# The normalised two-layer stage keeps its first product in 32-bit form and makes its second from unsplit values

## The chip, the cores and the metric

The kernel runs on one core of one Trainium2 chip. The metric is the device time of one execution in microseconds (us), the median of three runs; lower is better. Besides TensorE (PE, with its weight loads listed as PEld), VectorE (DVE), ScalarE (ACT), GpSimd (POOL) and SyncE (SP) work side by side, each from its own in-order instruction queue.

## The reference, cut to what matters

Four graph layers follow each other on a residual stream `x` of 16 blocks of 512 x 128. The third is the one the change is in; the fourth begins with its result.

```python
h = jnp.maximum(_layernorm(x, axis=-1), 0.0)
x = x + _L2_gnn_ref(h, adj, ...)
...
    agg = jnp.einsum('nm,bmd->bnd', A_hat, features)
    x = agg.reshape(-1, d)                                 # 16*512 rows, d = 128
    h = jax.nn.relu(_batchnorm(x @ W1.T + b1, g1, be1))    # 256 wide
    out = h @ W2.T + b2                                    # 128 wide
    out = _batchnorm(out, g2, be2)
...
def _batchnorm(x, gamma, beta):
    mu = jnp.mean(x, axis=0)
    var = jnp.var(x, axis=0)
    return (x - mu) * jax.lax.rsqrt(var + EPS) * gamma + beta
```

Both normalisations take their mean and variance over all 16 x 512 rows, so neither can be applied to any block before the product of all blocks is there.

## The kernel before, in words

The program is written by hand: each engine has a block of code, and semaphores tie the engines together. `pipeline(eng, start, unroll, lags, step)` runs a step function for j = 0 to 15 and some steps more; inside a step, `st.has(k)` works on block j - k, so one step touches several blocks, each at another stage of its way. The order inside a step function is the order of that engine's queue.

A product "of split values" has each operand as the sum of a high and a low part in the rounded 32-bit type (F32R). `product` (lines 305 to 309) issues three matmuls: high by high, high by low, low by high. Unsplit operands in plain 32-bit floats are used elsewhere in the program, as in the attention of the second and the fourth layer (line 681).

The third layer runs in two passes over the 16 blocks.

Pass A is `l2_step` on each engine (PE line 731 on, ACT 993 on, DVE 1385 on). Step j does: DVE the row statistics of block j (line 263); POOL their scaling (`ln_scale`, lines 268 to 292); ACT the normalised rows of block j-1 (`ln_apply`, line 300); DVE their split into `Nh`, `Nl` (1398, 1400); PE the aggregate of block j-2, 12 matmuls with the normalised adjacency; ACT and DVE the split of the aggregate into the two column arrays `Ch`, `Cl` (1001, 1405), which hold all 16 blocks; PE the first product z of block j-3, 2 halves of 3 matmuls; DVE the statistics of z straight from PSUM (`bn_stats`, line 1412). z itself is not kept.

Between the passes DVE turns the statistics into a scale and a bias (1448, 1437 to 1444), with one power on POOL (494).

Pass B is `l2b_step` (PE 764 on, ACT 1013 on, DVE 1453 on). Step j makes z of block j a second time from `Ch`, `Cl` (6 matmuls), ACT applies scale, bias and the relu from PSUM into `RZ` (1020, two instructions a block), DVE splits `RZ` into `Rh`, `Rl` (1459, 1461), PE makes the second product from the split values (6 matmuls, lines 773 to 782), ACT copies its high part into `Ch` (1026), DVE takes its statistics and the low part into `Cl` (1467, 1469). A second set of parameters follows (1473, POOL 502, 1442 to 1444).

The fourth layer, `att_step`, starts with POOL adding `Ch` and `Cl` into `OS` (line 510), ACT normalising that into `HT` (1056) and PE transposing it (524).

Of the kernel before, what the change touches and what calls it, by code (L numbers as in the profile page):

```python
# [16 lines left out]
F32 = mybir.dt.float32  # L17
F32R = mybir.dt.float32r
# [66 lines left out]
def program(nc, x, adj, Wg0, bg0, Wg1, bg1, Wih, Whh, bih, bhh, gat_W, gat_a,  # L85
            W1, b1, g1, be1, W2, b2, g2, be2, Wqkv, Wo, out):
    ctx = ExitStack()
    with ctx:
# [13 lines left out]
        Ch = sb("col_hi", [P, NB, T], F32R)  # L102
        Cl = sb("col_lo", [P, NB, T], F32R)
# [9 lines left out]
        bn_wh = sb("bn_wh", [P, 4, P], F32R)  # L113
        bn_wl = sb("bn_wl", [P, 4, P], F32R)
# [70 lines left out]
        Rh, Rl = carve(SR, 2048, 2, HALVES, T), carve(SR, 4096, 2, HALVES, T)  # L185
# [33 lines left out]
        OS = carve(SF, 2048, T)  # L219
# [93 lines left out]


# [26 lines left out]
        att = attention_events("att", "bn_in col t1 x_new t2 nt_hi nt w_hi w_split proj qt_hi qt sc u bias exp pt_mm "  # L341
# [114 lines left out]
        def _(pool):  # L456
# [62 lines left out]
        def _(pe):  # L519
# [212 lines left out]
            def l2_step(st):  # L732
# [31 lines left out]
            def l2b_step(st):  # L764
                if st.has(0):
                    b, r = st.b(0), st.ring(0, 2)
                    if st.from_(0, 2):
                        pe.wait_ge(l2_relu, b - 1)
                    for h in range(HALVES):
                        mm = product(pe, bank[2 * r + h][:, :], (bn_wh[:, h, :], bn_wl[:, h, :]),  # L770
                                     (colb(Ch, b), colb(Cl, b)))
                    mm.then_inc(l2_z2, 1)
                if st.has(1):
                    b, r = st.b(1), st.ring(1, 2)
                    pe.wait_ge(l2_r_split, b + 1)
                    if st.from_(1, 2):
                        pe.wait_ge(l2_o_split, b - 1)
                    for h in range(HALVES):
                        mm = product(pe, bank[4 + r][:, :], (bn_wh[:, 2 + h, :], bn_wl[:, 2 + h, :]),
                                     (Rh[:, r, h, :], Rl[:, r, h, :]), h == 0, h == HALVES - 1)  # L780
                    mm.then_inc(l2_o, 1)
            pe.wait_ge(l2_zstats, NB)
            pipeline(pe, 4, 2, 1, l2b_step)
# [40 lines left out]
            pe.wait_ge(l2_o_split, NB)  # L824
# [4 lines left out]
        def _(act):  # L829
# [6 lines left out]
            def prepare(groups):  # L836
                for g in groups:
# [6 lines left out]
                    elif kind == "bnw":  # L844
                        i = act.activation(bn_wh[:, :, :].rearrange("p a b -> p (a b)"), bk, ACT.Copy)
# [147 lines left out]
            def l2_step(st):  # L993
# [19 lines left out]
            def l2b_step(st):  # L1013
                if st.has(0):
                    b, r = st.b(0), st.ring(0, 2)
                    act.wait_ge(l2_z2, b + 1)
                    if st.from_(0, 2):
                        act.wait_ge(l2_r_split, b - 1)
                    for h in range(HALVES):
                        i = act.activation(RZ[:, r, h, :], bank[2 * r + h][:, :], ACT.Relu, bias=bbi[:, h:h + 1],  # L1020
                                           scale=bsc[:, h:h + 1])
                    i.then_inc(l2_relu, 1)
                if st.has(1):
                    b, r = st.b(1), st.ring(1, 2)
                    act.wait_ge(l2_o, b + 1)
                    act.activation(colb(Ch, b), bank[4 + r][:, :], ACT.Copy).then_inc(l2_o_hi, 1)
            act.wait_ge(bn_ready, 1)
            pipeline(act, 4, 2, 1, l2b_step)
# [3 lines left out]
            def att_step(st):  # L1032
# [30 lines left out]
            act.wait_ge(l2_o_split, NB)  # L1063
# [490 lines left out]
```

## Time and profile before

| what | value |
|---|---|
| median of 3 runs | 924.62 us (922.53 to 926.37) |
| the profiled execution | 922.63 us |
| its span, first to last instruction | 920.9 us |
| mean granted TensorE clock | 0.959 of full speed |
| busy: PE, DVE, ACT, POOL | 803.4, 695.5, 585.1, 260.7 us |
| chain that ended last, by engine | PE 57%, DVE 16%, ACT 12%, issue 10%, POOL 4% |

Busy time is a mean over stages with different limits, so the stages are read apart: pass A lies between about 614 and 692 us of the span, the parameters up to 696.7, pass B up to 754.3, the second parameters up to 759.6, and the fourth layer after that.

### The profile page before, as it was taken

What the parts mean: (1) busy time and instruction counts of PE and PEld (TensorE: products, weight loads), DVE (VectorE), ACT (ScalarE), POOL (GpSimd) and SP (SyncE); (2) the same over time, 40 slices, a digit from 0 to 9 for tenths busy, and PEclk for the clock granted to TensorE, in tenths of its full rate; (3) what the DMA queues carried; (4) which work ended last, traced back from release to release, by engine and by line L of the source; (5) the groups of instructions that cost most, each with busy time, mean ns of one, the idle gap of its engine ahead of it and who ended that gap; (6) DMA issues with size and microseconds to landing.
All of it is one profiled execution on the core that took longest, in us unless ns stands there. A gap on an engine that the chain in (4) does not pass through costs nothing.

```text
span 920.9 us, 14598 instructions
## 1 busy us (share of the span) xinstructions
PE 803.4 (87%) x3980; PEld 634.3 (69%) x3980; DVE 695.5 (76%) x1853; ACT 585.1 (64%) x1209; POOL 260.7 (28%) x753
## 2 busy tenths in 40 slices
PE   3999997889999999996699999988887865999996
PEld 3888876667779998775466666666765643777774
DVE  4688865697777777777779899877766984877874
ACT  4365533797676667653688998864443644877773
POOL 4444410000000000002645445145640005544420
PEclk9899999999999999998579999999998996999999
DMA  8400000000000000000000000001000000001101
GB/s 231 113 0 0 0 1 1 0 1 0 1 0 2 0 1 1 0 1 1 0 1 1 1 1 0 1 1 46 0 1 0 0 0 1 19 29 36 35 23 47
DMA packets 21452, 13.73 MB, mean 15 GB/s; under 512 B 749, under 2 KB 19866, under 8 KB 21402
## 3 DMA queue, kind: packets, MB, share of 16 engines
q1 hardware_dynamic: 21402, 13.13, 5.0%
q8 instruction: 23, 0.38, 0.2%
q14 instruction: 27, 0.22, 0.1%
HBM read 8.94 MB, written 4.19 MB: 14 GB/s over the span
## 4 chain that ended last, share of the span: by engine, by line
PE 57%; DVE 16%; ACT 12%; issue 10%; POOL 4%; DMA 1%; DVEq 1%; ACTq 0%; SPq 0%; POOLq 0%
PE bank L307 14%; PE bank L309 13%; PE bank L308 13%; PE bank L681 7%; PE bank L524 5%; ACT scratch_f L901 3%; PE bank L687 3%; DVE scratch_f L1246 2%; ACT scratch_f L300 2%; ACT scratch_f L910 1%; ACT scratch_f L1056 1%; DVE x_stream L1311 1%; DVE ln_stats L263 1%; POOL ln_root L286 1%; DVE scratch_r L1461 1%
## 5 line engine op out<-in xcount | busy, mean ns | idle before, releaser
L901 ACT ACTIVATE scratch_f<-bank,lstm_bias 128x512 f32<-128x512 f32 (+1 forms) x252 | 147.3, 639 | 25.2 <-PE bank L309 18.6
L524 PE MATMUL bank<-ident,scratch_f 128*128 128x128 f32 x720 | 108.8, 290 | 50.6 <-ACT scratch_f L1056 17.7
L300 ACT ACTIVATE scratch_f<-x_stream,ln_bias,ln_rstd 128x128 f32 (+1 forms) x256 | 104.9, 483 | 58.4 <-POOL ln_bias L292 58.4
L524 PEld LDWEIGHTS bank<-ident,scratch_f 128*128 128x128 f32 x720 | 85.9, 148 | 73.3 <-issue 26.4
L483 POOL TENSOR_TENSOR scratch_f<-col_hi,col_lo 128x512 f32 (+1 forms) x16 | 34.8, 2175 | 309.1 <-DVE col_lo L1262 279.5
L307 PE MATMUL bank<-col_hi,scratch_r 128*128 (+2 forms) x252 | 94.3, 374 | 6.7 <-ACT scratch_f L901 4.2
L681 PE MATMUL bank<-scratch_f 128*128 128x512 f32 (+3 forms) x256 | 95.7, 517 | 3.5 <-DVE scratch_f L1295 3.5
L307 PE MATMUL bank<-scratch_r 128*128 128x512 f32 (+4 forms) x224 | 84.5, 377 | 12.0 <-DVE state_lo L1262 8.6
L308 PE MATMUL bank<-col_lo,scratch_r 128*128 (+2 forms) x252 | 93.5, 371 | 0.0
L309 PE MATMUL bank<-col_hi,scratch_r 128*128 (+2 forms) x252 | 93.0, 369 | 0.0
L307 PE MATMUL bank<-adjT_hi,scratch_r 128*128 128x512 f32 x192 | 78.9, 411 | 11.9 <-DVE scratch_r L1400 7.6
L949 ACT ACTIVATE scratch_f<-scratch_f,soft_bias 128x512 f32<-128x512 f32 (+3 forms) x128 | 81.0, 635 | 0.9 <-issue 0.9
L309 PE MATMUL bank<-scratch_r 128*128 128x512 f32 (+4 forms) x224 | 79.0, 353 | 0.0
L308 PE MATMUL bank<-adjT_lo,scratch_r 128*128 128x512 f32 x192 | 76.0, 396 | 0.0
L309 PE MATMUL bank<-adjT_hi,scratch_r 128*128 128x512 f32 x192 | 76.0, 396 | 0.0
L681 PEld LDWEIGHTS bank<-scratch_f 128*128 128x128 f32 x256 | 46.6, 192 | 40.3 <-issue 33.8
L910 ACT ACTIVATE scratch_f<-scratch_f 128x512 f32<-128x512 f32 (+1 forms) x72 | 40.3, 588 | 53.5 <-DVE scratch_f L1239 34.4
L1246 DVE SCALAR_TENSOR_TENSOR scratch_f<-scratch_f 128x512 f32<-128x512 f32 (+1 forms) x72 | 44.8, 631 | 34.8 <-ACT scratch_f L910 34.7
L286 POOL TENSOR_TENSOR ln_root<-ln_dvar,neg_half 128x4 f32<-128x4 f32 x64 | 66.2, 1034 | 5.0
L307 PEld LDWEIGHTS bank<-col_hi,scratch_r 128*128 128x128 f32 x252 | 47.7, 189 | 17.3 <-issue 4.7
L263 DVE BATCH_NORM_STATS2 ln_stats<-x_stream 128x6 f32 (+1 forms) x256 | 55.6, 281 | 4.6 <-issue 4.1
L274 POOL TENSOR_TENSOR ln_diff<-ln_stats 128x4 f32<-128x4 f32 x64 | 16.4, 256 | 150.2 <-DVE ln_stats L263 149.8
(193 smaller groups left out, 1948.2 us busy)
## 6 DMA issues: line engine op xcount, KB each, us to landing
x_stream<-in_x SPq DMA_DIRECT2D x16, 256.0 KB, 5.3
out_x<-x_stream SPq DMA_DIRECT2D x16, 256.0 KB, 2.3
adj_rows<-in_adj SPq DMA_DIRECT2D x2, 1024.0 KB, 5.7
scratch_f<-in_L_gnn_Whh SPq DMA_DIRECT2D x1, 768.0 KB, 9.6
scratch_f<-in_L_gnn_W SPq DMA_DIRECT2D x2, 128.0 KB, 2.2
scratch_f<-in_L_gnn_Wqkv SPq DMA_DIRECT2D x1, 192.0 KB, 3.3
scratch_f<-in_L_gnn_Wg SPq DMA_DIRECT2D x2, 64.0 KB, 5.6
gat_w<-in_L_gnn_W SPq DMA_DIRECT2D x1, 64.0 KB, 2.0
```

The source lines that it names most:

```text
L263: i = dve.bn_stats(stats[:, r, c, :], X[:, bass.ds(b, 1), c, :].rearrange("p o d -> p (o d)"))
L286: pool.tensor_tensor(ln_p[:, :], ln_v[:, :], neg_half[:, :], ALU.pow).then_inc(ln_root, 1)
L300: i = act.activation(N[:, st.ring(lag, ring), c, :], X[:, bass.ds(b, 1), c, :].rearrange("p o d -> p (o d)"), ACT.Relu, bias=nbias[:, r, c ...
L307: pe.matmul(o, w[0], xv[0], start=first, stop=False)
L308: pe.matmul(o, w[0], xv[1], start=False, stop=False)
L309: return pe.matmul(o, w[1], xv[0], start=False, stop=last)
L524: mm = pe.transpose(bank[bk][:, i * P:(i + 1) * P], s, ident[:, :])
L681: mm = pe.matmul(bank[7][:, t0:T], N[:, r, c, :], PT[:, c, t0:T], start=(c == 0), stop=(c == CH - 1))
L901: i = act.activation(tile_view(TG[:, k, g, :], p), tile_view(bank[4 * k + g], p), ACT.Tanh, bias=lstm_bias[:, p - 1, g:g + 1], scale=1.0 i ...
L910: act.activation(tile_view(TC[:, k, :], p), tile_view(CC[:, k, :], p), ACT.Tanh, scale=0.5).then_inc(cell_tanh, 1)
L949: act.activation(U[:, r, c, 0:w], U[:, r, c, 0:w], ACT.Exp, bias=soft_b[:, r, c:c + 1], accum_out=den[:, r, c:c + 1]).then_inc(s["exp"], 1)
L1246: dve.scalar_tensor_tensor(out=tile_view(HF[:, k, :], p), in0=tile_view(TG[:, k, 3, :], p), scalar=1.0, in1=tile_view(TC[:, k, :], p), op0 ...
```

## The change: what it does

- `Ch` and `Cl` give their memory, once the second layer is over, to `ZK` ("z_kept"): z of both halves of all 16 blocks as plain 32-bit values.
- Pass A splits the aggregate into two-block rings `Bh`, `Bl` instead of `Ch`, `Cl`. ACT copies both halves of z from PSUM into `ZK` and signals `l2_zkept`; DVE's `bn_stats` waits for that signal and reads `ZK`; PE reuses the z banks after it.
- Pass B has one stage a step. ACT reads z from `ZK`, PE makes the second product with two matmuls of unsplit 32-bit values (`w2_cols` by `RZ`), DVE takes the statistics and copies the result into `ZK[:, 0]`. The repeated first product, the split of `RZ` and ACT's copy are gone.
- The fourth layer's ACT reads that copy directly; POOL's addition into `OS` is gone.
- In the preparation only W1's half of the weights is split; W2's half is copied.

The diff by engine and place, cut to its core:

Memory and helpers:

```diff
-        Ch = sb("col_hi", [P, NB, T], F32R)
-        Cl = sb("col_lo", [P, NB, T], F32R)
+        with nc.sbuf_tensor("col_hi", [P, NB, T], F32R) as Ch, nc.sbuf_tensor("col_lo", [P, NB, T], F32R) as Cl:
+            pass
+        ZK = sb("z_kept", [P, HALVES, NB, T])
...
+        def z_kept(h, b):
+            return colb(ZK[:, h], b)
+        def o_kept(b):
+            return colb(ZK[:, 0], b)
```

POOL, fourth layer:

```diff
-            def att_step(st):
-                if st.has(0):
...
-                    pool.tensor_tensor(OS, colb(Ch, b).bitcast(F32), colb(Cl, b).bitcast(F32),
-                                       ALU.add).then_inc(att["bn_in"], 1)
-                if st.has(1):
-                    ln_scale(pool, st, 1, 3)
-            pool.wait_ge(l2_o_split, NB)
-            pipeline(pool, 4, 2, 1, att_step)
+            pipeline(pool, 2, 2, 0, lambda st: ln_scale(pool, st, 0, 3))
```

PE, pass A:

```diff
                     if st.from_(3, 2):
-                        pe.wait_ge(l2_zstats, b - 1)
+                        pe.wait_ge(l2_zkept, b - 1)
                     for h in range(HALVES):
                         mm = product(pe, bank[2 + 2 * r + h][:, :], (bn_wh[:, h, :], bn_wl[:, h, :]),
-                                     (colb(Ch, b), colb(Cl, b)))
+                                     (Bh[:, r, :], Bl[:, r, :]))
```

PE, pass B:

```diff
+                b, r = st.b(0), st.ring(0, 2)
+                pe.wait_ge(l2_relu, b + 1)
+                if st.from_(0, 2):
+                    pe.wait_ge(l2_kept, b - 1)
+                for h in range(HALVES):
+                    mm = pe.matmul(bank[6 + r][:, :], w2_cols[:, h, :], RZ[:, r, h, :], start=(h == 0),
+                                   stop=(h == HALVES - 1))
+                mm.then_inc(l2_o, 1)
+            pipeline(pe, 4, 2, 0, l2b_step)
```

ACT, pass A:

```diff
-                    act.activation(colb(Ch, b), bank[r][:, :], ACT.Copy).then_inc(l2_agg_hi, 1)
+                    if st.from_(2, 2):
+                        act.wait_ge(l2_z, b - 1)
+                    act.activation(Bh[:, r, :], bank[r][:, :], ACT.Copy).then_inc(l2_agg_hi, 1)
+                if st.has(3):
+                    b, r = st.b(3), st.ring(3, 2)
+                    act.wait_ge(l2_z, b + 1)
+                    for h in range(HALVES):
+                        i = act.activation(z_kept(h, b), bank[2 + 2 * r + h][:, :], ACT.Copy)
+                    i.then_inc(l2_zkept, 1)
```

ACT, pass B:

```diff
+                b, r = st.b(0), st.ring(0, 2)
+                if st.from_(0, 2):
+                    act.wait_ge(l2_o, b - 1)
+                for h in range(HALVES):
+                    i = act.activation(RZ[:, r, h, :], z_kept(h, b), ACT.Relu, bias=bbi[:, h:h + 1],
+                                       scale=bsc[:, h:h + 1])
+                i.then_inc(l2_relu, 1)
```

ACT, fourth layer:

```diff
-                    act.wait_ge(att["bn_in"], b + 1)
...
-                    act.activation(HT, OS, ACT.Identity, bias=bbi[:, 2:3], scale=bsc[:, 2:3]).then_inc(att["col"], 1)
+                    act.activation(HT, o_kept(b), ACT.Identity, bias=bbi[:, 2:3], scale=bsc[:, 2:3]).then_inc(att["col"], 1)
```

DVE, preparation:

```diff
+                        split_lo(bn_wl[:, :, :].rearrange("p a b -> p (a b)"), bk[:, 0:HALVES * P],
+                                 bn_wh[:, :, :].rearrange("p a b -> p (a b)"))
+                        i = dve.tensor_copy(w2_cols[:, :, :].rearrange("p a b -> p (a b)"), bk[:, HALVES * P:4 * P])
```

DVE, pass A:

```diff
-                    dve.wait_ge(l2_z, b + 1)
+                    dve.wait_ge(l2_zkept, b + 1)
                     apart(dve)
                     for h in range(HALVES):
-                        i = dve.bn_stats(bst1[:, h, bass.ds(b, 1), :].rearrange("p o s -> p (o s)"),
-                                         bank[2 + 2 * r + h][:, :])
+                        i = dve.bn_stats(bst1[:, h, bass.ds(b, 1), :].rearrange("p o s -> p (o s)"), z_kept(h, b))
```

DVE, pass B:

```diff
+                b, r = st.b(0), st.ring(0, 2)
+                dve.wait_ge(l2_o, b + 1)
+                apart(dve)
+                dve.bn_stats(bst2[:, bass.ds(b, 1), :].rearrange("p o s -> p (o s)"),
+                             bank[6 + r][:, :]).then_inc(l2_o_stats, 1)
+                dve.tensor_copy(o_kept(b), bank[6 + r][:, :]).then_inc(l2_kept, 1)
```

Two places show what this does to the queues. The first is ACT's loop of pass A: the end of one block's normalised rows (`ln_apply`), the copy of the aggregate's high part, and the begin of the next block's rows. Before:

```order
L300 ISA
L300 ACTIVATE scratch_f<-x_stream,ln_bias,ln_rstd 128x128
L1001 ISA [waits l2_agg]
L1001 ACTIVATE col_hi<-bank 128x512
L298 REGISTER_ALU [waits l2_h_split]
L300 ISA [waits ln_scale_ready]
```

With the change (`scratch_r` at line 992 is the ring `Bh`):

```order
L302 ISA
L302 ACTIVATE scratch_f<-x_stream,ln_bias,ln_rstd 128x128
L991 REGISTER_ALU [waits l2_agg]
L992 ACTIVATE scratch_r<-bank 128x512 [waits l2_z]
L997 ISA [waits l2_z]
L997 ACTIVATE z_kept<-bank 128x512
L997 ISA
L997 ACTIVATE z_kept<-bank 128x512
L300 REGISTER_ALU [waits l2_h_split]
L302 ISA [waits ln_scale_ready]
```

Two copies that wait for PE's product of block j-3 now stand ahead of the normalised rows of the next block.

The second is PE's loop of pass B, one block. Before (`col_hi`, `col_lo` give the repeated first product, `scratch_r` is the split `RZ`):

```order
L307 ISA [waits l2_relu]
L307 MATMUL bank<-col_hi,bn_wh 128x512
L308 REGISTER_ALU
L308 MATMUL bank<-col_lo,bn_wh 128x512
L309 MATMUL bank<-col_hi,bn_wl 128x512
L307 MATMUL bank<-col_hi,bn_wh 128x512
L308 MATMUL bank<-col_lo,bn_wh 128x512
L309 MATMUL bank<-col_hi,bn_wl 128x512
L777 REGISTER_ALU [waits l2_r_split]
L307 MATMUL bank<-scratch_r,bn_wh 128x512 [waits l2_o_split]
L308 MATMUL bank<-scratch_r,bn_wh 128x512
L309 MATMUL bank<-scratch_r,bn_wl 128x512
```

With the change (`scratch_f` is `RZ`, `w_cols` is `w2_cols`), between the branch into the loop and the next block:

```order
L77 UNCONDITIONAL_BRANCH
L77 ISA
L767 REGISTER_ALU [waits l2_relu]
L769 MATMUL bank<-scratch_f,w_cols 128x512 [waits l2_o_kept]
L769 MATMUL bank<-scratch_f,w_cols 128x512
```

Twelve matmuls a block became two, and PE waits for ACT's relu itself where it waited for DVE's split of it.

## Rows read from the trace of the kernel before

**Rows 1.** Busy time by stretch: pass A, the start and the rest of pass B
```profile
core 0: us, PE busy (x) PEld busy (x) DVE busy (x) ACT busy (x) POOL busy (x), PEclk, DMA share, GB/s
614.00:692.00 78.00, 69.62 (x293) 53.51 (x292) 56.44 (x160) 32.33 (x73) 44.56 (x152) 1.00 0.04 14
700.20:705.50 5.30, 5.28 (x12) 4.13 (x13) 3.08 (x5) 0.60 (x1) 0.00 (x0) 0.50 0.00 0
705.50:754.30 48.80, 42.54 (x169) 30.36 (x167) 43.16 (x70) 28.66 (x43) 0.00 (x0) 1.00 0.00 0
```

**Rows 2.** Instructions in order of time, pass A: start us, us, engine, line, [idle before]
```profile
659.38 1.65 ACT L300 ACTIVATE scratch_f<-x_stream,ln_bias,ln_rstd 128x128 f32 x4 [2.97 <-POOL ln_bias L292]
...
662.36 0.49 PE L307 MATMUL bank<-adjT_hi,scratch_r 128*128 128x512 f32 x1 [1.31 <-DVE scratch_r L1400]
...
663.96 0.29 DVE L263 BATCH_NORM_STATS2 ln_stats<-x_stream 128x6 f32 x1
...
665.59 0.60 ACT L1001 ACTIVATE col_hi<-bank 128x512 f32 x1 [0.80 <-PE bank L309]
...
666.35 0.39 PE L309 MATMUL bank<-col_hi,bn_wl 128*128 x1
...
666.96 0.69 DVE L1412 BATCH_NORM_STATS2 bn_stats<-bank 128x512 f32 x1
...
668.18 0.29 DVE L263 BATCH_NORM_STATS2 ln_stats<-x_stream 128x6 f32 x1
...
669.13 1.65 ACT L300 ACTIVATE scratch_f<-x_stream,ln_bias,ln_rstd 128x128 f32 x4 [2.95 <-POOL ln_bias L292]
```

**Rows 3.** Order of time: the last statistics of z, and the first relu
```profile
692.03 0.69 DVE L1412 BATCH_NORM_STATS2 bn_stats<-bank 128x6 f32<-128x512 f32 x1 [0.41 <-issue]
...
696.74 2.78 ACT L1020 ACTIVATE scratch_f<-bank,bn_bias,bn_scale 128x512 f32<-128x512 f32 x4 [7.18 <-DVE bn_bias L1444]
```

**Rows 4.** Order of time: two rounds inside pass B
```profile
725.59 0.69 DVE L1467 BATCH_NORM_STATS2 bn_stats<-bank 128x512 f32 x1
...
727.04 0.39 PE L309 MATMUL bank<-scratch_r,bn_wl 128*128 128x512 f32 x1
...
727.56 0.60 ACT L1026 ACTIVATE col_hi<-bank 128x512 f32 x1 [0.34 <-PE bank L309]
...
732.29 0.70 DVE L1467 BATCH_NORM_STATS2 bn_stats<-bank 128x512 f32 x1
```

**Rows 5.** Groups by line, pass B (698 to 755): count | busy us, mean ns | idle before
```profile
L1461 DVE TENSOR_TENSOR scratch_r<-scratch_f,scratch_r 128x1024 fp32r<-128x1024 f32 x16 | 19.6, 1225 | 0.6
...
L1467 DVE BATCH_NORM_STATS2 bn_stats<-bank 128x512 f32 (+1 forms) x16 | 11.1, 695 | 3.0 <-issue 3.0
L1459 DVE CAST scratch_r<-scratch_f 128x1024 fp32r<-128x1024 f32 x16 | 11.0, 690 | 6.5 <-ACT scratch_f L1020 6.5
L1469 DVE TENSOR_TENSOR col_lo<-bank,col_hi 128x512 f32 (+1 forms) x15 | 10.1, 674 | 0.0
```

**Rows 6.** Order of time, PE, second layer: four unsplit matmuls, two records each
```profile
508.43 3.60 PE L681 MATMUL bank<-scratch_f 128*128 128x512 f32 x8
511.86 0.38 PE L524 MATMUL bank<-ident,scratch_f 128*128 128x128 f32 x2
```

**Rows 7.** Order of time: end of pass B to the fourth layer's first column
```profile
754.29 0.60 ACT L1026 ACTIVATE col_hi<-bank 128x512 fp32r<-128x512 f32 x1 [2.37 <-PE bank L309]
...
757.88 1.26 POOL L510 TENSOR_TENSOR scratch_f<-col_hi,col_lo 128x512 f32<-128x512 f32 x1
758.02 1.14 DVE L1442 TENSOR_TENSOR bn_scale<-bn_rstd,vec_cols 128x1 f32<-128x1 f32 x1 [0.74 <-POOL bn_rstd L502]
759.19 0.16 DVE L1443 TENSOR_TENSOR bn_shift_scaled<-bn_shift,bn_scale 128x1 f32<-128x1 f32 x1
...
759.57 0.81 ACT L1056 ACTIVATE scratch_f<-scratch_f,bn_bias,bn_scale 128x512 f32<-128x512 f32 x1 [3.02 <-DVE bn_bias L1444]
```

**Rows 8.** Groups by line and shape, 600 to 920: ACT from PSUM and from SBUF
```profile
L1020 ACT ACTIVATE scratch_f<-bank,bn_bias,bn_scale 128x512 f32<-128x512 f32 x32 | 23.1, 774 | 18.6 <-PE bank L309 9.8 <-DVE bn_bias L1444 7.2 <-DVE scratch_r L1461 1.6
...
L1056 ACT ACTIVATE scratch_f<-scratch_f,bn_bias,bn_scale 128x512 f32<-128x512 f32 x16 | 12.9, 804 | 4.4 <-DVE bn_bias L1444 3.0 <-POOL scratch_f L510 1.4
```

More of the change, by code:

```diff
@@ L112, in program @@
         gat_w = sb("gat_w", [P, P])
-        bn_wh = sb("bn_wh", [P, 4, P], F32R)
-        bn_wl = sb("bn_wl", [P, 4, P], F32R)
+        bn_wh = sb("bn_wh", [P, HALVES, P], F32R)
+        bn_wl = sb("bn_wl", [P, HALVES, P], F32R)
+        w2_cols = sb("w2_cols", [P, HALVES, P])
         wo32 = sb("wo32", [P, P])
@@ L184, in program @@
         Nh, Nl = carve(SR, 0, 2, CH, D), carve(SR, 1024, 2, CH, D)
-        Rh, Rl = carve(SR, 2048, 2, HALVES, T), carve(SR, 4096, 2, HALVES, T)
+        Bh, Bl = carve(SR, 2048, 2, T), carve(SR, 3072, 2, T)
         N = carve(SF, 0, 4, CH, D)
@@ L218, in program @@
         NT = carve(SF, 2048, T)
-        OS = carve(SF, 2048, T)
         NTh, NTl = carve(SR, 0, 2, T), carve(SR, 1024, 2, T)
@@ L340, in program @@
                                "pt_act ag_mm ag out_mm rden final")
-        att = attention_events("att", "bn_in col t1 x_new t2 nt_hi nt w_hi w_split proj qt_hi qt sc u bias exp pt_mm "
+        att = attention_events("att", "col t1 x_new t2 nt_hi nt w_hi w_split proj qt_hi qt sc u bias exp pt_mm "
                                "pt_dve pt_act ag_mm ag out_mm rden final")
@@ L344, in program @@
         l2_agg, l2_agg_hi, l2_agg_split = sem("l2_agg"), sem("l2_agg_hi"), sem("l2_agg_split")
-        l2_z, l2_zstats = sem("l2_z"), sem("l2_z_stats")
+        l2_z, l2_zkept, l2_zstats = sem("l2_z"), sem("l2_z_kept"), sem("l2_z_stats")
         bn_var, bn_rs, bn_ready = sem("bn_var"), sem("bn_rs"), sem("bn_ready")
-        l2_z2, l2_relu, l2_r_hi, l2_r_split = sem("l2_z2"), sem("l2_relu"), sem("l2_r_hi"), sem("l2_r_split")
-        l2_o, l2_o_hi, l2_o_stats, l2_o_split = sem("l2_o"), sem("l2_o_hi"), sem("l2_o_stats"), sem("l2_o_split")
+        l2_relu = sem("l2_relu")
+        l2_o, l2_o_stats, l2_kept = sem("l2_o"), sem("l2_o_stats"), sem("l2_o_kept")
         causal_ready, mask_ready = sem("causal_ready"), sem("mask_ready")
@@ L764, in l2b_step @@
             def l2b_step(st):
[L765 to L783, printed above, removed]
+                b, r = st.b(0), st.ring(0, 2)
[7 more added lines that the diff above has]
+            pipeline(pe, 4, 2, 0, l2b_step)
             def att_step(st):
@@ L823, in _ @@
             pe.wait_ge(att["w_split"], 1)
-            pe.wait_ge(l2_o_split, NB)
+            pe.wait_ge(l2_kept, NB)
             pipeline(pe, 8, 4, 4, att_step)
@@ L844, in prepare @@
                     elif kind == "bnw":
-                        i = act.activation(bn_wh[:, :, :].rearrange("p a b -> p (a b)"), bk, ACT.Copy)
+                        i = act.activation(bn_wh[:, :, :].rearrange("p a b -> p (a b)"), bk[:, 0:HALVES * P], ACT.Copy)
                     elif kind == "wih":
@@ L1013, in l2b_step @@
             def l2b_step(st):
[L1014 to L1026, printed above, removed]
+                b, r = st.b(0), st.ring(0, 2)
[5 more added lines that the diff above has]
+                i.then_inc(l2_relu, 1)
             act.wait_ge(bn_ready, 1)
-            pipeline(act, 4, 2, 1, l2b_step)
+            pipeline(act, 4, 2, 0, l2b_step)
             def att_step(st):
@@ L1062, in att_step @@
                     ln_apply(act, st, 1, 3, 4)
-            act.wait_ge(l2_o_split, NB)
+            act.wait_ge(l2_o_stats, NB)
             act.activation(w_qkh, w_qk[:, :], ACT.Copy).then_inc(att["w_hi"], 1)
@@ L1453, in l2b_step @@
             def l2b_step(st):
-                if st.has(0):
-                    b, r = st.b(0), st.ring(0, 2)
-                    dve.wait_ge(l2_relu, b + 1)
-                    if st.from_(0, 2):
-                        dve.wait_ge(l2_o, b - 1)
-                    dve.tensor_copy(Rh[:, r, :, :], RZ[:, r, :, :]).then_inc(l2_r_hi, 1)
-                    dve.wait_ge(l2_r_hi, b + 1)
-                    dve.tensor_tensor(Rl[:, r, :, :], RZ[:, r, :, :], Rh[:, r, :, :].bitcast(F32),
-                                      ALU.subtract).then_inc(l2_r_split, 1)
-                if st.has(1):
-                    b, r = st.b(1), st.ring(1, 2)
-                    dve.wait_ge(l2_o_hi, b + 1)
-                    apart(dve)
-                    dve.bn_stats(bst2[:, bass.ds(b, 1), :].rearrange("p o s -> p (o s)"),
-                                 bank[4 + r][:, :]).then_inc(l2_o_stats, 1)
-                    dve.tensor_tensor(colb(Cl, b), bank[4 + r][:, :], colb(Ch, b).bitcast(F32),
-                                      ALU.subtract).then_inc(l2_o_split, 1)
-            pipeline(dve, 4, 2, 1, l2b_step)
+                b, r = st.b(0), st.ring(0, 2)
[4 more added lines that the diff above has]
+                dve.tensor_copy(o_kept(b), bank[6 + r][:, :]).then_inc(l2_kept, 1)
+            pipeline(dve, 4, 2, 0, l2b_step)
             dve.wait_ge(l2_o_stats, NB)
```

9 lines of the change are left out of this document (2 added, 7 removed).

## The prediction

> **What bounds the kernel now.** I read the busy time by stretch first, then the instructions in order of time inside each stretch that the change touches, and the groups by line for prices. The reader should see in them that three stretches have three different limits.
>
> Pass A takes 78 us, of which PE is busy for 69.6 [rows 1], so something else sets its pace. From one block's normalised rows at 659.38 to those two blocks later at 669.13 it is 9.75 us, 4.88 a block, and each time ACT has stood idle for almost 3 us waiting for POOL's scaling [rows 2]. The limit is a round through four engines: DVE's row statistics, POOL's scaling, ACT's normalised rows, DVE's split. PE waits 1.31 us for it in one block of two.
>
> Pass B is DVE's. Two of its rounds take 732.29 - 725.59 = 6.70 us, 3.35 a block [rows 4], and DVE's four instructions on a block add up to 1.225 + 0.690 + 0.695 + 0.674 = 3.28 us [rows 5]. Two of them, 1.92 us, are the split of the relu's result. Pass B begins with the first relu at 696.74 [rows 3] and ends with the release of ACT's last copy at 754.29 [rows 7]: 57.55 us. Its first 5.30 us run at a granted clock of 0.50, the lower level of 1.2 GHz, after PE had waited for the parameters; the rest runs at 1.00, 2.4 GHz [rows 1].
>
> Between the passes everything waits for the chain of parameters, 692.03 to 696.74 [rows 3], and after pass B for a second such chain [rows 7].
>
> **Pass B, the term that carries the sum.** Removed per block: six matmuls of the repeated first product, four of the other six, DVE's split, ACT's copy. What stays is relu, two unsplit matmuls, statistics and a copy.
>
> - PE: four unsplit matmuls of 512 columns go from 508.43 to 511.86, start to start [rows 6], 0.86 us each, so 1.72 a block at the full clock; the last result comes 3.60 - 3.43 = 0.17 later. At half the clock a block is 3.43.
> - ACT: the two relus. Four from PSUM took 2.78 us [rows 3] at 0.77 for one [rows 8], so they follow each other by 0.67. With a source in SBUF the same kind of instruction takes 0.804 instead of 0.774 [rows 8]. A pair is then 0.70 + 0.80 = 1.50.
> - A release: PE's result at 727.04 + 0.39 to ACT's start at 727.56 [rows 4] is 0.13. I use it for every step.
> - DVE: statistics and copy, priced by 0.695 and 0.674 [rows 5], 1.37.
>
> `RZ` has room for two blocks, so a round covers two: product 1.72 + 0.17, release 0.13, pair of relus 1.50, release 0.13, in sum 3.65, or 1.83 a block. That is more than PE's own 1.72, and DVE's round (1.89 + 0.13 + 1.37 + 0.13 = 3.52, 1.76 a block) is just below it. PE has now waited from the end of pass A until the first relu, longer than before, so I let it start at the lower clock for the same 5.30 us: 1.55 blocks. Then 14.45 blocks x 1.83 = 26.4. From the first relu: 1.50 + 0.13 + 5.30 + 26.4 + 0.17 + 0.13 = 33.6 us instead of 57.55: **-23.9**. The ends: 1.72 a block, where PE alone counts, gives 1.6 us more gain, no slow start 2.5 more; 2.1 a block, where loop bookkeeping comes on top of the handing over, 3.9 less.
>
> The reading of `ZK` speaks against the change a little. The rows make it 0.03 us an instruction [rows 8], and that is in the 1.83. The Trainium skill ("Perfetto Trace Analysis", Optimizing Scalar/DVE Operations) gives ScalarE an access overhead of about 93 ns on SBUF and 51 ns on PSUM. By it the pair would be 0.02 us longer and pass B, as an estimate, 0.2 us; the rows are taken.
>
> **Pass A.** Added: two ACT copies a block, and two waits. A copy from PSUM costs 0.60 [rows 2]; with the same overlap of 0.1 as the relus a pair is 1.1. On ACT they fit: z ends at 666.35 + 0.39 = 666.74, ACT is done with the aggregate at 666.19 and idle until 669.13 [rows 2], so the normalised rows queued behind the copies start on time. On DVE the statistics of z move from 666.96 to about 667.9, and behind them the row statistics at 668.18, for which POOL waits. So a longer round matters, over three blocks: z's end to its statistics 0.22, from them to the row statistics 1.22 (666.96 to 668.18), from those to the normalised rows 5.17 (663.96 to 669.13), from those to the aggregate 2.98 (659.38 to 662.36), from that to the end of z 4.38 (662.36 to 666.74): 13.97 [rows 2]. Three blocks now take 3 x 4.88 = 14.63, so it is 0.66 short of counting. With 1.1 more it is 15.07: 0.44 over, five times in 15 blocks, **+2.2**. The bounds are 0, if that slack is larger, and 1.1 x 16 = 17.6, if every block bears the pair in full. I take the value near the lower end, since ACT's idle time covers the copies.
>
> At the end nothing covers them: the statistics at 692.03 start one pair later, and with them the parameters [rows 3]: **+1.1**.
>
> **The hand-over.** DVE's last statistics no longer wait for ACT's copy of 0.60 [rows 7]: -0.6. DVE's scale took 1.14 us while POOL's addition ran beside it (757.88 to 759.14), and the like instruction after it 0.16 [rows 7]. POOL adds nothing now: -1.0. Together **-1.6**.
>
> **At nothing:** the other 15 additions of POOL, since ACT waited for POOL for 1.4 us in all of the fourth layer's columns [rows 8] (if those showed, the gain would be 1.4 larger); the preparation, which splits half and copies half of the same elements; statistics from SBUF instead of PSUM, the same count of elements. No DMA is moved.
>
> **Sum.** -23.9 + 2.2 + 1.1 - 1.6 = -22.2. The profiled execution took 922.63 us: 900.4. The median of the runs shown lies 2.0 higher, which gives 902.4. I forecast 901.
>
> **The rivals.**
>
> *The copies show in pass A.* DVE waits for ACT, which waits for PE, and each wait shifts the next. If each pair of blocks bears a pair of copies it is 8.8 us instead of 2.2, 908; if each block does, 17.6, 916. For it speaks that the three-block round is within 0.7 us of counting; against it, ACT's 2.95 us of idle time in the right place [rows 2].
>
> *The clock stays low in pass B.* PE waits briefly for every block, and if the grant stays at 0.50, as in the first 5.30 us, 16 blocks x 3.43 = 54.9, and 56.9 with its ends: the gain of pass B falls to 0.7 us, and the median is about 925.6, no change. Against it: pass B ran at 1.00 for 48.8 us with PE idle for 13% of it (42.54 busy) [rows 1], and now it would be idle for 0.11 of 1.83, 6%. The Trainium skill ("TensorE: Matmul & The Clock Gate", A second HAM failure mode: psum-queue depth-cycling) tells of a kernel in which short waits of PE between groups of matmuls made the clock fall again and again. By that rule it would be this rival; the trace of before does not bear it out.
>
> *Slower: pass A becomes serial.* The copies stand in ACT's queue ahead of the next normalised rows. If PE had no aggregate ready while it waits for them, a round would hold one block: 1.1 of copies, 0.26 of releases, 2.98 and 4.38 [rows 2], 8.7 us instead of 4.88. Over 15 blocks that is 57 us, some 956 in all. It decides from the point where a block of pass A takes 4.88 + 24.4 / 15 = 6.5 us, for then the rest of the gain is eaten. Against it: the normalised rows and the banks have room for two blocks, so the round holds two, 4.36 a block.
>
> *The change doesn't do what it says.* The listing of PE's queue excludes it: pass B has two matmuls a block and no first product.
>
> **How the numbers follow.** The forecast, 894 to 907, gets 0.80: its lower end is 901 less 2.2 (pass A free), 1.6 and 2.5 (the ends of pass B). The copies showing in pass A get 0.12, a lower clock 0.03, a serial pass A 0.03, and 0.02 is left below 894. The range reaches to 913, into the first rival, for one pair of copies in each two blocks (6.6) with 2.1 a block in pass B (3.9). About 0.5%, 4.6 us, is what a measurement can tell from no change. Faster by more is 0.80 + 0.12 + 0.02 = 0.94, no change 0.03, slower 0.03.
>
> **What would show it.** Right: blocks of pass B come every 1.8 us after a slow start of some 5 us, with PE busy nearly throughout; pass A keeps about 4.9 to 5.1 us a block; the scale after pass B takes 0.2 us. Wrong: a pass A of over 85 us, gaps in PE between blocks of pass B, a granted clock of 0.50 in its second half, or relus that take longer than 1.5 us a pair.

## The result, and the profile after

The changed kernel takes 902.71 us (median of four runs, 900.88 to 903.35) against 924.42 us of the kernel before in the same session (922.53 to 926.37): a ratio of 0.9768, 95% interval 0.9745 to 0.9791. The forecast was 901.0. Its profiled execution took 902.46 us, 900.7 of span.

To see where the 20.2 us of span went, the program is cut at five events that every version has: the first normalised rows of pass A on ACT, the first relu, the first and the last statistics of pass B on DVE, and the fourth layer's first column `HT`. The table gives the time from one event to the next, for both kernels and all experiments below (one profiled execution each, in us):

| version | start of pass A | to the first relu | to the first statistics | 15 blocks | to `HT` | to the end | sum from pass A |
|---|---|---|---|---|---|---|---|
| before | 604.50 | 92.24 | 7.09 | 51.10 | 4.64 | 161.33 | 316.40 |
| changed | 605.51 | 95.81 | 5.39 | 28.19 | 3.68 | 162.12 | 295.19 |
| changed, again | 607.01 | 95.82 | 5.40 | 28.17 | 3.69 | 162.11 | 295.19 |
| z kept only | 606.15 | 95.80 | 6.53 | 44.87 | 3.68 | 161.57 | 312.45 |
| unsplit only | 605.60 | 92.22 | 5.41 | 45.73 | 4.65 | 161.29 | 309.30 |
| statistics from PSUM | 604.29 | 92.66 | 5.40 | 28.06 | 3.68 | 161.91 | 291.71 |
| PE kept busy | 609.23 | 95.80 | 3.60 | 28.05 | 3.69 | 161.53 | 292.67 |
| four in `RZ` | 605.41 | 95.81 | 5.39 | 26.49 | 3.67 | 161.63 | 292.99 |
| four banks | 604.99 | 95.76 | 5.40 | 28.07 | 3.67 | 161.71 | 294.61 |
| four of both | 606.12 | 95.63 | 5.40 | 26.28 | 3.68 | 161.09 | 292.08 |
| POOL's addition | 604.32 | 95.83 | 5.40 | 28.15 | 4.65 | 161.65 | 295.68 |
| all pieces | 607.43 | 92.62 | 3.61 | 25.85 | 3.69 | 162.30 | 288.07 |

The two executions of the changed kernel agree to 0.02 us in each stage, while the start of pass A alone moved by 1.50. So a stage can be read far more finely than a whole run. Between versions that have the same code in a stage the scatter is larger: the 15 blocks take 28.05 to 28.19 us in the changed kernel and in the versions that leave pass B's blocks as they are, and the last stage 161.09 to 162.30 in all versions with the changed fourth layer.

Pass B is where the gain is, as [rows 1] and [rows 4] let expect. Busy time by stretch after the change (pass A; the start of pass B; the rest of it; columns as in [rows 1]):

```profile
614.00:695.50 81.50, 71.31 (x297) 53.92 (x295) 56.60 (x161) 47.62 (x105) 44.91 (x154) 1.00 0.04 13
702.90:706.20 3.30, 3.30 (x4) 1.49 (x5) 0.00 (x0) 1.34 (x2) 0.00 (x0) 0.50 0.00 0
706.20:734.80 28.60, 28.55 (x61) 10.20 (x59) 19.96 (x45) 21.25 (x28) 0.00 (x0) 0.99 0.00 0
```

PE is now busy for nearly all of pass B and keeps the upper clock in it once its slow start is over. Pass A is longer, and ACT's busy time in it went from 32.33 to 47.62 us: the copies of z.

The groups by line of pass B (700 to 736 us), the answer to [rows 5]: of four DVE instructions a block two are left, and they take as long as before (699 and 673 ns, where it was 695 and 674).

```profile
L769 PE MATMUL bank<-scratch_f,w_cols 128*128 128x512 f32 x64 | 31.9, 648 | 7.4 <-ACT scratch_f L1015 7.4
L1015 ACT ACTIVATE scratch_f<-z_kept,bn_bias,bn_scale 128x512 f32 x24 | 18.2, 805 | 4.3 <-PE bank L769 4.3
...
L1447 DVE BATCH_NORM_STATS2 bn_stats<-bank 128x512 f32 x12 | 8.4, 699 | 0.6
L1449 DVE COPY z_kept<-bank 128x512 f32 x12 | 8.1, 673 | 0.0
```

The same stretch in order of time, two blocks in the steady part:

```profile
717.95 1.52 ACT L1015 ACTIVATE scratch_f<-z_kept,bn_bias,bn_scale 128x512 f32 x2 [0.39 <-PE bank L769]
...
719.59 0.30 PEld L769 LDWEIGHTS bank<-scratch_f,w_cols 128*128 128x128 f32 x2 [0.75 <-DVE z_kept L1449]
...
719.82 1.52 ACT L1015 ACTIVATE scratch_f<-z_kept,bn_bias,bn_scale 128x512 f32 x2 [0.35 <-PE bank L769]
719.83 0.70 DVE L1447 BATCH_NORM_STATS2 bn_stats<-bank 128x512 f32 x1
...
720.44 0.67 DVE L1449 COPY z_kept<-bank 128x512 f32 x1
...
721.45 0.30 PEld L769 LDWEIGHTS bank<-scratch_f,w_cols 128*128 128x128 f32 x2 [0.70 <-DVE z_kept L1449]
...
721.72 1.52 ACT L1015 ACTIVATE scratch_f<-z_kept,bn_bias,bn_scale 128x512 f32 x2 [0.39 <-PE bank L769]
```

A pair of relus ends at 717.95 + 1.52 = 719.47, and PE's next product begins 0.12 later; the next pair ends at 721.34, and PE begins 0.11 later. ACT starts the pair after next 2.13 after the product began. That is a round of 1.52 + 0.12 + 2.13 = 3.77 for two blocks. The trace puts PE's wait down to DVE's copy instead; which of the two it is, the experiments on the rings decide.

Pass A and the hand-overs follow in the next sections, beside the runs that test them.

### The profile page after: what moved, and what is told of

It reads as the page before. It is cut to its first block, busy times and chain, and to the rows that moved or that the text cites. A ratio compares the mean times of both kernels' runs of the same rounds, so it can differ in the third digit from the quotient of the medians.

```text
span 900.7 us, 14229 instructions
## 1 busy us (share of the span) xinstructions
PE 785.8 (87%) x3852; PEld 610.0 (68%) x3852; DVE 666.3 (74%) x1822; ACT 592.9 (66%) x1225; POOL 239.8 (27%) x737
## 4 chain that ended last, share of the span: by engine, by line
PE 53%; DVE 16%; issue 12%; ACT 11%; POOL 4%; DVEq 1%; DMA 1%; ACTq 0%; POOLq 0%; SPq 0%
PE bank L309 12%; PE bank L311 12%; PE bank L310 12%; PE bank L680 7%; PE bank L523 5%; ACT scratch_f L890 3%; PE bank L686 3%; DVE scratch_f L1237 2%; ACT scratch_f L302 2%; ACT scratch_f L899 1%; DVE ln_stats L265 1%; ACT scratch_f L1046 1%; POOL ln_root L288 1%; DVE z_kept L1449 1%; DVE x_stream L1302 1%
```

## Experiments

### Each half of the change alone

The first run keeps z but makes the second product from split values again. In PE's step of pass B (DVE's split of `RZ` is put back as well, not shown):

```diff
-                    mm = pe.matmul(bank[6 + r][:, :], w2_cols[:, h, :], RZ[:, r, h, :], start=(h == 0),
-                                   stop=(h == HALVES - 1))
+                    mm = product(pe, bank[6 + r][:, :], (bn_wh[:, 2 + h, :], bn_wl[:, 2 + h, :]),
+                                 (Rh[:, r, h, :], Rl[:, r, h, :]), h == 0, h == HALVES - 1)
```

> Only half of the change: z is kept as in the changed kernel, but the second product is made from split values again, six matmuls a block, and DVE splits the relu's result as before. Theory (pass B was DVE's, and the split was what filled it): DVE's round is as long as before, 1.92 of split and 1.37 of statistics and copy = 3.3 us a block, so pass B takes 54 to 56 us where before it took 57.55; with the 3.5 us that pass A and its drain lost and the 1.5 that the hand-over won, the whole is at 922 to 925 us, as good as before. Rival (the repeated first product was the cost): 96 matmuls fewer at 0.227 us each take 22 us off, about 903.

It took 921.15 us against 923.85, ratio 0.9963 (0.9942 to 0.9984). The rival's 903 is out: 96 matmuls fewer did not take 22 us off. But pass B took 51.40 us from the first relu to the last statistics, not 54 to 56; in the kernel before it was 58.19 between the same two events. DVE's instructions in order of time, one block:

```profile
711.55 0.69 DVE L1457 BATCH_NORM_STATS2 bn_stats<-bank 128x6 f32<-128x512 f32 x1
...
712.16 0.68 DVE L1459 COPY z_kept<-bank 128x512 f32<-128x512 f32 x1
712.75 0.68 DVE L1449 CAST scratch_r<-scratch_f 128x1024 fp32r<-128x1024 f32 x1
713.47 1.23 DVE L1451 TENSOR_TENSOR scratch_r<-scratch_f,scratch_r 128x1024 fp32r<-128x1024 f32 x1
714.62 0.69 DVE L1457 BATCH_NORM_STATS2 bn_stats<-bank 128x6 f32<-128x512 f32 x1
```

No idle time stands in these rows, and from start to start they make 0.61 + 0.59 + 0.72 + 1.15 = 3.07 us. The sum of durations, 3.28 [rows 5], counted the overlap of one instruction's end with the next one's start. In the kernel before, this chain filled only every second block. PE, ACT and DVE there, from two rounds:

```profile
725.27 0.39 PE L309 MATMUL bank<-col_hi,bn_wl 128*128 x1
...
725.78 1.45 ACT L1020 ACTIVATE scratch_f<-bank,bn_bias,bn_scale 128x512 f32<-128x512 f32 x2 [0.75 <-PE bank L309]
...
727.34 0.69 DVE L1459 CAST scratch_r<-scratch_f 128x1024 fp32r<-128x1024 f32 x1 [0.47 <-ACT scratch_f L1020]
...
729.22 0.69 DVE L1467 BATCH_NORM_STATS2 bn_stats<-bank 128x512 f32 x1
...
730.42 0.68 DVE L1459 CAST scratch_r<-scratch_f 128x1024 fp32r<-128x1024 f32 x1
```

From the statistics at 729.22 to those at 732.29 [rows 4] it is 3.07, with no wait of DVE in it. From 725.59 [rows 4] to 729.22 it is 3.63: there DVE waits for a relu, which itself began when PE's repeated first product (from `col_hi`) had ended at 725.66. So DVE was the limit of the kernel before in half of its blocks only. In this run, without the repeated product and ACT's copy, 14 of the 15 blocks are 3.07 apart; the last, with no split behind it, takes 1.90.

The second run leaves z made twice and only takes the split out of the second product (PE's part; DVE's split goes too, not shown):

```diff
-                        mm = product(pe, bank[4 + r][:, :], (bn_wh[:, 2 + h, :], bn_wl[:, 2 + h, :]),
-                                     (Rh[:, r, h, :], Rl[:, r, h, :]), h == 0, h == HALVES - 1)
+                        mm = pe.matmul(bank[4 + r][:, :], w2_cols[:, h, :], RZ[:, r, h, :], start=(h == 0),
+                                       stop=(h == HALVES - 1))
```

> The other half alone, in the kernel before: z is still made twice and its first result dropped, and only the second product takes unsplit values (two plain 32-bit matmuls a block instead of six, no split of the relu's result on DVE). Theory: DVE's part falls to 1.4 us a block and PE becomes the limit, six matmuls of 0.227 and 1.72 for the unsplit ones = 3.08 us a block against 3.35; pass B takes about 51 to 53 us, the whole is 5 to 6 us faster than before, about 918. Rival (the split was the whole cost, PE has room): blocks of about 1.8 us, near 900.

It took 916.85 us, ratio to before 0.9911 (0.9884 to 0.9939). PE in order of time, from one block's second product to the next one's:

```profile
716.64 1.88 PE L780 MATMUL bank<-scratch_f,w_cols 128*128 128x512 f32 x4
...
717.96 0.79 PE L308 MATMUL bank<-col_hi,bn_wh 128*128 x1
...
719.74 1.88 PE L780 MATMUL bank<-scratch_f,w_cols 128*128 128x512 f32 x4
```

The blocks are 3.10 apart, and PE alone fills them: 3.08 was expected. Four unsplit records stand in 1.72 us where six split matmuls took 6 x 0.227 = 1.36, so on PE the unsplit product is the dearer one.

By the table, pass B became 6.8 us shorter by the first half, 7.1 by the second, and 24.6 by both. With only z kept the pace is DVE's 3.07 a block, with only the split gone it is PE's 3.10: each half relieves one engine and stops at the other, and neither pace is far below the 3.35 of before. Only both together remove both limits.

### Why pass A became longer

In the changed kernel the statistics wait until ACT has copied both halves. This run lets DVE read z from PSUM while ACT copies, crosswise: DVE takes the second half while ACT copies the first, then they change over. DVE's part (ACT's and PE's waits are not shown):

```diff
-                    for h in range(HALVES):
-                        i = dve.bn_stats(bst1[:, h, bass.ds(b, 1), :].rearrange("p o s -> p (o s)"), z_kept(h, b))
-                    i.then_inc(l2_zstats, 1)
+                    for h in (1, 0):
+                        if h == 0:
+                            dve.wait_ge(l2_zk0, b + 1)
+                        i = dve.bn_stats(bst1[:, h, bass.ds(b, 1), :].rearrange("p o s -> p (o s)"),
+                                         bank[2 + 2 * r + h][:, :])
+                        i.then_inc(l2_zs1 if h else l2_zstats, 1)
```

> The changed kernel, but DVE takes the statistics of z from PSUM at the same time as ACT copies it (DVE begins with the second half, ACT with the first, then they change over), so the statistics no longer wait for both copies. Theory (pass A grew by 2.46 us and its drain by 1.11 because the statistics wait for a pair of copies of 1.1 us): both go, and the end of z(15) is again where the kernel before had it counted from the start of pass A; 2 to 3.5 us faster than the changed kernel. Rival (ACT's added occupancy, 1.1 us a block ahead of the normalised rows, is what lengthened pass A): pass A stays 2.5 us longer than before, only the drain's 1.1 us can go.

It took 899.45 us, ratio to before 0.9738 (0.9709 to 0.9766). Whole runs hardly tell that from the changed kernel; the stage does: 92.66 us to the first relu, 3.15 less than 95.81 and 0.42 more than before. ACT does the same copies as in the changed kernel (48.52 us busy in pass A, 47.62 there), so ACT's occupancy is not the cause; the order of copy and statistics is. In pass A of the changed kernel the copies of the aggregate start like this:

```profile
648.05 0.57 ACT L992 ACTIVATE scratch_r<-bank 128x512 fp32r<-128x512 f32 x1
...
653.47 0.58 ACT L992 ACTIVATE scratch_r<-bank 128x512 fp32r<-128x512 f32 x1
...
658.02 0.60 ACT L992 ACTIVATE scratch_r<-bank 128x512 fp32r<-128x512 f32 x1 [0.62 <-PE bank L311]
...
663.04 0.58 ACT L992 ACTIVATE scratch_r<-bank 128x512 fp32r<-128x512 f32 x1
```

5.42, 4.55, 5.02: long, short, middle, and so on over nine blocks, which take 45.81 us from 632.67 to 678.48; three of them take 14.99 to 15.44, on average 15.27. With the statistics from PSUM the copies come evenly, 4.84 to 4.89 us apart between 636 and 680:

```profile
655.67 0.58 ACT L994 ACTIVATE scratch_r<-bank 128x512 fp32r<-128x512 f32 x1
...
660.51 0.58 ACT L994 ACTIVATE scratch_r<-bank 128x512 fp32r<-128x512 f32 x1
```

DVE's rows of that run, for one block:

```profile
657.57 0.70 DVE L1408 BATCH_NORM_STATS2 bn_stats<-bank 128x512 f32 x1
...
658.18 0.68 DVE L1408 BATCH_NORM_STATS2 bn_stats<-bank 128x512 f32 x1
658.78 0.29 DVE L265 BATCH_NORM_STATS2 ln_stats<-x_stream 128x6 f32 x1
```

The row statistics of the next block (658.78) follow behind the z statistics at once, with no wait for a copy between.

The drain is read at the end of pass A of the changed kernel, in order of time:

```profile
695.07 0.39 PE L311 MATMUL bank<-scratch_r,bn_wl 128*128 128x512 f32 x1
695.50 1.09 ACT L997 ACTIVATE z_kept<-bank 128x512 f32<-128x512 f32 x2 [0.62 <-PE bank L311]
...
696.62 0.69 DVE L1403 BATCH_NORM_STATS2 bn_stats<-z_kept 128x6 f32<-128x512 f32 x1 [0.42 <-issue]
...
701.32 0.81 ACT L1015 ACTIVATE scratch_f<-z_kept,bn_bias,bn_scale 128x512 f32<-128x512 f32 x1 [4.73 <-DVE bn_bias L1434]
```

The last product ends at 695.46. The statistics start 1.16 after it instead of 0.04 (before, it ended at 691.60 + 0.39, and they began at 692.03 [rows 3]): 1.12 of the 3.57 by which the stage to the first relu grew. The other 2.45 is pass A's own.

### The slow start of pass B

PE stands idle between the passes. Here it makes 30 products more in that time, whose results nobody uses:

```diff
+            for _ in range(30):
+                pe.matmul(bank[0][:, :], bn_wh[:, 0, :], Bh[:, 0, :], start=True, stop=True)
             pipeline(pe, 4, 2, 0, l2b_step)
```

> The changed kernel with 30 more matmuls of rounded values between pass A and pass B, whose results nobody uses; they fill the 7.4 us in which PE waits for the parameters. Theory (the first 3.3 us of pass B ran at a granted clock of 0.50 because PE had stood idle before): the first block's product starts at full clock, the first two statistics of pass B follow the first relu pair by 1.9 and 3.6 us and pass B is 1.5 to 2 us shorter. Rival (the slow start has to do with the unsplit matmuls themselves, or ACT's first relus set it anyway): the granted clock at the start of pass B is 0.50 as before or pass B is as long, within 0.5 us.

It took 901.08 us, ratio to before 0.9739 (0.9707 to 0.9771). Busy time by stretch of this run (between the passes; the first two products of pass B):

```profile
698.90:706.60 7.70, 7.06 (x32) 5.51 (x31) 4.54 (x13) 2.66 (x5) 1.70 (x5) 1.00 0.00 0
706.60:710.20 3.60, 3.60 (x9) 1.44 (x9) 1.28 (x3) 2.87 (x4) 0.00 (x0) 1.00 0.00 0
```

The grant is 1.00, 2.4 GHz, where it was 0.50, and the first statistics follow the first relu by 3.60 us instead of 5.39. So it was the idle stretch before that made the start slow, not the unsplit matmuls, and it cost 1.8 us. The 15 blocks behind it, 28.05 us, are as long as in versions with the slow start (28.06 with the statistics from PSUM).

### Which round sets 1.88 us a block

Two rings of two could: `RZ` between ACT and PE, or the banks between PE and DVE. Three runs make the one, the other and both four deep (the diffs show the rings and their waits alone).

```diff
-        RZ = carve(SF, 2048, 2, HALVES, T)
+        RZ = carve(SF, 2048, 4, HALVES, T)
...
-                if st.from_(0, 2):
-                    act.wait_ge(l2_o, b - 1)
+                if st.from_(0, 4):
+                    act.wait_ge(l2_o, b - 3)
```

> The changed kernel with room for four blocks instead of two in RZ, the relu's result; nothing else. Blocks of pass B came every 1.88 us there. Theory (the round through RZ sets that: relu pair 1.52, release 0.12, product 2.05 until its end is seen, release 0.08 = 3.77 for two blocks): the round then spans four blocks and no longer counts, PE's own 1.72 a block is left, 16 blocks of about 1.73, pass B 2 us shorter than 33.5. Rival (PE waits for DVE's copy out of PSUM, as the trace names DVE's line as the releaser of PE's waits): 1.88 stays.

```diff
-                if st.from_(0, 2):
-                    pe.wait_ge(l2_kept, b - 1)
+                if st.from_(0, 4):
+                    pe.wait_ge(l2_kept, b - 3)
                 for h in range(HALVES):
-                    mm = pe.matmul(bank[6 + r][:, :], w2_cols[:, h, :], RZ[:, r, h, :], start=(h == 0),
+                    mm = pe.matmul(bank[4 + st.ring(0, 4)][:, :], w2_cols[:, h, :], RZ[:, r, h, :], start=(h == 0),
```

> The changed kernel with four PSUM banks instead of two for the second product; nothing else. Theory of the round through RZ: 1.88 us a block stays, no gain. Rival (the releaser that the trace names, DVE's copy, is what PE waits for): blocks of 1.73, pass B 2 us shorter.

> Both rings of four. If the round through RZ alone counts, it is as fast as the run with four blocks in RZ alone (1.73 a block); if the two rounds are nearly equal and each takes over when the other is gone, only this run falls to 1.73 and each alone gains less than 1 us. PE's own four passes of 0.43 a block are the floor in any case.

The runs took 901.60, 901.46 and 900.75 us, which alone says nothing. The 15 blocks do: 28.19 us in the changed kernel, 26.49 with four in `RZ`, 28.07 with four banks, 26.28 with both. The round through `RZ` sets the pace; it gives 1.70 back. Four banks alone give 0.12, no more than the scatter between versions; on top of four in `RZ` they give a further 0.21. With four in `RZ` alone most blocks come alternately 1.70 and 1.80 to 1.86 us apart, 3.50 to 3.56 for two, near the 3.52 that the prediction put for DVE's round; with both they come every 1.69 to 1.74 us but for two (2.14 at the slow start, and 1.84), which is PE's own time.

What PE's line waits for, between 710 and 730 us, in the changed kernel and then with four banks:

```profile
L769 PEld LDWEIGHTS bank<-scratch_f,w_cols x44: 186/190/190, 710.1 to 730.0; 128*128 128x128 f32 x44
its engine sat idle before it (us, times) until:
  DVE z_kept L1449: 7.3, 10
```

```profile
L769 PEld LDWEIGHTS bank<-scratch_f,w_cols x42: 186/190/191, 710.0 to 729.3; 128*128 128x128 f32 x42
its engine sat idle before it (us, times) until:
  DVE z_kept L1449: 7.3, 10
```

The two rows on `z_kept` are the same, though in the second kernel the copy that PE's code waits for belongs to a block two blocks further back. PE waits for relu and bank together, and the row names only one of them. The end of the relus against PE's start, read above, gave the right one.

### POOL's addition put back

One addition on POOL at its old place; nobody uses its result:

```diff
+            pool.wait_ge(l2_kept, NB)
+            pool.tensor_tensor(carve(SF, 2048, T), o_kept(0), z_kept(1, 0), ALU.add).then_inc(pool_add, 1)
             pipeline(pool, 2, 2, 0, lambda st: ln_scale(pool, st, 0, 3))
```

> The changed kernel with one addition of 128 x 512 on POOL put back at the place where the kernel before had its first one, as pass B ends; nobody uses its result. Theory (in the kernel before it made DVE's small multiplication for the scale take 1.14 us instead of 0.16, since the two ran at the same time): the multiplication takes about 1.1 us again, and the fourth layer's first column and the end come 1.0 us later than in the changed kernel. Rival (it was long for another reason, such as its wait for POOL's power): 0.16 as in the changed kernel, no shift.

It took 901.88 us; the stage up to `HT` went from 3.68 to 4.65 us. The hand-over in the changed kernel, in order of time, and then the same place in this run:

```profile
734.80 0.06 DVE L255 MEMSET pad<- 1x1 f32 x1 [0.45 <-PE bank L769]
...
738.00 0.16 DVE L1432 TENSOR_TENSOR bn_scale<-bn_rstd,vec_cols 128x1 f32<-128x1 f32 x1 [0.74 <-POOL bn_rstd L512]
...
738.58 0.81 ACT L1046 ACTIVATE scratch_f<-z_kept,bn_bias,bn_scale 128x512 f32<-128x512 f32 x1 [2.64 <-DVE bn_bias L1434]
```

```profile
736.65 1.26 POOL L516 TENSOR_TENSOR scratch_f<-z_kept 128x512 f32<-128x512 f32 x1
736.79 1.14 DVE L1435 TENSOR_TENSOR bn_scale<-bn_rstd,vec_cols 128x1 f32<-128x1 f32 x1 [0.74 <-POOL bn_rstd L513]
```

A multiplication of one column of 128 takes 1.14 us instead of 0.16 and ends 0.02 after POOL's addition. The theory holds for the hand-over, to the hundredth of [rows 7]. That the end would come 1.0 later as well did not hold: from pass A on the run took 295.68 us against 295.19, since its last stage was 0.47 shorter, which is within the scatter of that stage.

### All pieces

Statistics from PSUM, both rings of four, and 24 products between the passes whose results nobody uses, together, timed beside the changed kernel.

> All that the runs before pointed to, put on the changed kernel at once: statistics of z from PSUM beside ACT's copies, rings of four for the relu's result and for the second product's banks, and 24 matmuls whose results nobody uses between the passes. From the stages of those runs: pass A and its drain 3.15 us shorter, the start of pass B 1.8, its blocks 1.9; if they add up, the time from pass A's first normalised rows to the end falls from 295.2 to 288.3 us and the median of the runs is 6 to 7 us below that of the changed kernel beside it. Rival (they cover each other, since each shifts where the next wait ends): under 4 us.

> The changed kernel as it is, timed beside the run with all pieces: 901 to 904 us, and the same stages as in its first trace; the time from the fourth layer's first column to the end (162.1 us there, 161.3 in the kernel before) shows how much of that difference of 0.8 is scatter between executions.

All pieces: 897.34 us, ratio to before 0.9702 (0.967 to 0.9735). The changed kernel beside it: 904.58 us, ratio 0.977 (0.974 to 0.98). From the start of pass A it is 288.07 us, where the stages added up to 288.3. The pieces do add, since each lies in a stage of its own. The blocks gave 2.3 us instead of 1.9: with PE kept busy the first one takes 1.72 and not 2.14. This is the fastest version measured here.

## Why the prediction was right

The time was 1.7 us off, and the sum of terms 2 us: -22.2 forecast, -20.2 in the span. The prediction's own sum ended at 902.4, and 901 was forecast without a reason given for the difference. That 902.4 lies within 0.3 us of the measured median is luck: the gain was 2.0 smaller, but the median lay only 0.25 above the profiled execution, where 2.0 had been added. Point by point:

- **Pass B**, -23.9: from the first relu (701.32) to the release of DVE after the last product (734.80) it is 33.48 us instead of 57.55 [rows 3, 7], -24.07. That it is so near is luck in part, for two errors of some 0.8 us cancel in it. The slow start was put at 5.30 us of PE's work, a loss of 2.5; PE worked at a grant of 0.50 for 3.9 us, and with PE kept busy the start was 1.8 us shorter. That is 0.7 gained. The blocks came every 28.19 / 15 = 1.88 us, not 1.83: relu and release were right (1.52 and 0.12 for 1.50 and 0.13), but from the product's begin to ACT's next start it was 2.13, not 1.89 + 0.13. Over 15 blocks that is about 0.8 lost. The mechanism of the pace, the round through `RZ`, is shown by the run with four blocks in it.
- "Pass B is DVE's", because DVE's four instructions add up to 3.28 where a block took 3.35, was the step that failed, though the sum did not use it: the chain is 3.07 long from start to start, and in every second block DVE waited for a relu behind PE's repeated product. It made the first experiment's expectation 2.6 to 4.6 us too long. Nor are the 5.30 us at the lower clock the first of pass B: the first relu started at 696.74, and PE's first matmul at that clock at 700.22.
- **Pass A**, +2.2: 2.45. The pace repeats over three blocks, as in the round over three that was forecast; three take 15.27 us on average, put at 15.07. The loss was larger there than forecast but fell in fewer blocks: the nine lost 2.16 (43.65 us before, from 631.67 to 675.32). That the wait for the copies is the cause is shown by the run without it; that the round has just the five members of the forecast's sum is argued, not shown. **The drain**, +1.1: 1.12. Together 3.57, of which reading the statistics from PSUM gives 3.15 back.
- **The hand-over**, -1.6: 754.29 to 759.57 [rows 7] is 5.28 us, 734.80 to 738.58 is 3.78: -1.50. POOL's addition put back costs 0.97 of it, put at 1.0.
- **At nothing**: for POOL's other additions it held in the sense that the fourth layer did not become faster: 162.12 us after `HT`, 161.33 before. No run puts the other 15 back. Why it is 0.79 longer stays open. The second execution of the same kernel has it too (162.11), but other versions with the same fourth layer lie between 161.09 and 162.30, so it can't be put down to the change as such.
- The remaining 1.01 us lies ahead of pass A, where the only change is in the preparation. A second execution of the same program began pass A 1.50 later, so these runs can't tell a cause from scatter.
- **The rivals.** Copies showing in every pair of blocks, the low clock throughout and a serial pass A are all out: pass A is 2.45 longer, and the grant is 0.99 in pass B behind its start, although PE waits in nearly every block. The Trainium skill's falling clock from short waits ("TensorE: Matmul & The Clock Gate", A second HAM failure mode: psum-queue depth-cycling) did not come about here. The relu from SBUF took 805 ns on average where it had taken 774 from PSUM [rows 8], the 0.03 that the rows had promised.

## What to carry to other kernels

Where each half of a change relieves another engine, cost every engine's round with the change made by halves: here the halves gave 6.8 and 7.1 us of pass B and the whole 24.6. Add up starts, not durations, when you ask whether an engine is full. And when a result is kept by a copy, let whoever needs it next read the source beside the copy, not behind it; where a wait has two conditions, compare the end of each with the start, since the trace named only one here, and the wrong one.

## What the runs showed of the hardware

- A DVE instruction of 0.16 us can take as long as a large one of POOL beside it: 1.14 us next to the addition at 736.65, both ending within 0.02 of each other. The Trainium skill ("SBUF — State Buffer", Who interferes with whom) says that a DVE instruction with two inputs in SBUF contends with a POOL instruction that reads SBUF; the three versions with the addition (before, unsplit only, POOL's addition) took 1.14, all the others 0.16.
- An unsplit 32-bit product of 128 x 512 takes 1.72 / 2 = 0.86 us of PE where the three matmuls of a split one take 0.68, and still wins here once z is kept, because its operand needs no split of 0.72 + 1.15 = 1.87 us a block on DVE.
- While PE stood idle between the passes its grant fell to 0.50, 1.2 GHz, and stayed there into its work. Busy time by stretch, columns as in [rows 1], for the kernel before and then for the changed one:

```profile
698.90:700.20 1.30, 0.00 (x0) 0.00 (x0) 1.27 (x3) 0.62 (x1) 0.00 (x0) 0.50 0.00 0
700.20:705.70 5.50, 5.48 (x13) 4.32 (x14) 3.08 (x5) 0.60 (x1) 0.00 (x0) 0.50 0.00 0
```

```profile
700.10:702.88 2.78, 0.00 (x0) 0.00 (x0) 0.59 (x3) 1.56 (x3) 1.41 (x5) 0.50 0.00 0
702.88:706.80 3.92, 3.92 (x5) 1.85 (x6) 0.09 (x2) 1.46 (x3) 0.00 (x0) 0.50 0.00 0
```

The grant was 1.00 up to 698.9 and 700.0, and again from 705.8 and 706.9. PE began its work 1.3 us after the fall in the kernel before and 2.8 after it in the changed one, so 5.5 us of its work ran at the lower level there and 3.9 here.
